# A chain of modulated 1-D convolutions on one core: a re-ordered prologue, edge stages in tiles of 64 columns, and the taps' copies divided between ScalarE and GpSimd

## Chip, core and metric

The kernel runs on one core of a Trainium2 chip. The metric is the device time in microseconds of one execution; of several runs the median counts.

## What is computed

Four layers follow each other on x of 32 samples, 64 channels and 1024 positions, in fp32, and x is added at the end. Each layer scales its 64 x 64 x 3 weights by a style vector of the sample, normalises them per output channel, and convolves: layer 0 plainly, layer 1 transposed with stride 2 and then blurred, layer 2 plainly, layer 3 blurred and then with stride 2.

```python
def _layer(x, style, w, b, mw, mb, typ):
    s = style @ mw.T + mb
    weight = SCALE * w * s[:, None, :, None]
    demod = lax.rsqrt(jnp.sum(weight * weight, axis=(2, 3)) + EPS)
    weight = weight * demod[:, :, None, None]
    ...
out = x
for i, typ in enumerate(('same', 'upsample', 'same', 'downsample')):
    out = _layer(out, style, weights[i], biases[i], mod_w[i], mod_b[i], typ)
x = x + out
```

## The kernel before

The engines' programs are written out by hand, each with its own order; semaphores join them. Samples are taken in 16 pairs, one sample in partitions 0 to 63 and one in 64 to 127.

The layers are not run one by one. Layer 0 is computed by itself for the even and the odd positions (layer0_even into p_le, layer0_odd into p_lo). Layers 1 to 3 are first composed into one set of taps per sample: make_A scales layer 3's taps, compose_R multiplies by layer 2's (V_st), compose_H by layer 1's with the blur (F_st). ScalarE and VectorE bring the result to Hw (evac_H, sum_taps), sum_blocks adds sums of neighbouring taps, and place_H copies the taps of each sample to the other half of the partitions, where the products need them too. product_2, product_1, product_1_mid and product_3 then apply the taps to u (layer 0's output and differences of it, make_diffs) and to uu (second differences, make_uu). VectorE puts the products together (add_parts makes s_sb, add_mid e_sb, finish z_sb) and adds x (add_x).

The outermost positions of all 32 samples go through the layers one after the other, in four small steps: edge_x0, edge_y, edge_z and edge_out on TensorE, each scaled by VectorE out of bank p_m2 (counted by e_read) and offset by GpSimd (finish_x0, finish_y, finish_z, finish_out). put_edges writes the results to the output tiles.

**The main loop** on TensorE runs over the pairs. Turn p holds layer 0 of pair p + 1 (for pair 1 in the prologue), compose_R(p + 2), product_2(p), product_1(p), compose_H(p + 2), product_1_mid(p) and product_3(p). Where they fall due, edge_y, edge_z and edge_out stand at the end of turns 0, 1 and 2, behind a wait for s_sb, since they write the bank that add_parts reads.

**The prologue** computes the style vectors, the squared weights' sums (wsum) and from both the normalisation (dt, then sqrt on ScalarE, then demodulation on VectorE in three parts), makes layer 2's transposed taps (w2T), layer 3's (G_mv, o_st by oT) and layer 1's (FT, then F_st). GpSimd waits for e2, one of the normalised vectors, and then makes prod, y_st and F_dup. F_dup is a second copy of three blocks of F_st, which the last six matmuls of compose_H(0) need:

```python
                if p == 0:
                    pe.wait_ge(made["F_dup"], 1)
                for c in range(3):
                    for s in range(2):
                        ins = part(p_Ho, 1, s, NF + c, 2, 1, c + 2, start=False, stop=(c == 2))
```

At the very start TensorE multiplies a zeroed tile four times (L420); nothing reads the result. The queue of SP holds all loads of x and all stores; LATE says in which turn the first store is issued, and between which pairs are stored at another place of the turn.

## Time and profile before

| | us |
|---|---|
| median of 3 runs (168.2 to 170.15) | 169.01 |
| the profiled execution | 168.33 |
| its span, first to last instruction | 166.5 |
| TensorE busy | 158.8 |
| VectorE busy | 131.8 |
| GpSimd busy | 94.4 |
| ScalarE busy | 56.4 |

The time of an execution holds the span and 1.83 us around it. PE is TensorE's matmul stream, PEld its weight loads, DVE VectorE, ACT ScalarE, POOL GpSimd, SP the queue of DMAs. A fp32 matmul of the program appears as two passes and two weight loads. In the timeline rows "[idle before <-releaser]" tells how long the engine stood before the first of them and for whom; "issue" means that no releaser shows. Rows of a timeline merge instructions of one form that follow closely.

### The profile page before, as it was taken

The page shows a single profiled execution, that of the slowest core. Times are in us where ns is not written, and L with a number is a line of the kernel's source. Part 1 is how long each engine was busy: PE and PEld are TensorE (multiplying, and loading weights), DVE is VectorE, ACT ScalarE, POOL GpSimd, SP SyncE. Part 2 cuts the span into 40 slices and gives each one's busy share as a digit, 9 for nine tenths or more (in the row PEclk, how much of TensorE's full clock was granted, in tenths as well). Part 3 has the DMA queues.
Part 4 walks back from the last instruction along what each step waited for, and adds up shares of the span by engine and source line. Part 5 has one row for each costly group of instructions (what it writes and reads, how often), then busy time and mean ns, then how long its engine had stood idle before and what let it go on. Part 6 is the DMA issues. An engine that isn't in the chain of part 4 may idle for free. (4 is left out here: it accounts for less than half of the span.)

```text
span 166.5 us, 8946 instructions
## 1 busy us (share of the span) xinstructions
PE 158.8 (95%) x3975; PEld 146.1 (88%) x3975; DVE 131.8 (79%) x229; ACT 56.4 (34%) x127; POOL 94.4 (57%) x155
## 2 busy tenths in 40 slices
PE   7999999999999999999999999999999999999970
PEld 5687888959789789999899999999999999999960
DVE  7859877788868869778696969696979797969993
ACT  3245561323142332334251514243434334231120
POOL 7209908596493977456373829191919192837530
PEclk9959999999999999999999999999999999999998
DMA  4982000120302204335343445353634242030314
GB/s 119 274 212 14 2 4 4 55 79 4 125 8 65 68 4 126 130 130 190 105 183 118 182 133 186 129 193 111 213 110 145 88 143 101 7 126 4 132 74 180
DMA packets 13990, 17.81 MB, mean 107 GB/s; under 512 B 5216, under 2 KB 5760, under 8 KB 13952
## 3 DMA queue, kind: packets, MB, share of 16 engines
q1 hardware_dynamic: 13888, 17.22, 31.1%
q8 instruction: 31, 0.51, 1.4%
q14 instruction: 7, 0.06, 0.1%
q10 hardware_dynamic: 64, 0.02, 0.1%
HBM read 8.85 MB, written 8.39 MB: 104 GB/s over the span
## 5 line engine op out<-in xcount | busy, mean ns | idle before, releaser
L190 POOL TENSOR_TENSOR Hw<-Hw 128x192 f32<-128x192 f32 x15 | 9.0, 598 | 50.8 <-DVE Hw L885 50.8
L546 PE MATMUL p_m<-uu,Hw 64*64 64x128 f32 x992 | 31.6, 269 | 0.0
L546 PEld LDWEIGHTS p_m<-uu,Hw 64*64 64x64 f32 x992 | 29.4, 132 | 0.1
L466 PE MATMUL p_lo<-xin,w0s 64*64 64x259 f32 x384 | 27.7, 406 | 0.1
L309 POOL COPY Hw<-Hw 64x896 f32<-64x896 f32 x15 | 25.8, 1722 | 1.0
L466 PE MATMUL p_le<-xin,w0s 64*64 64x260 f32 x384 | 26.3, 389 | 0.0
L511 PE MATMUL p_le<-R_sb,F_st 64*64 64x128 f32 (+2 forms) x768 | 25.8, 266 | 0.3 <-issue 0.3
L536 PE MATMUL p_m<-u,Hw 64*64 64x256 f32 x384 | 25.4, 375 | 0.0
L896 DVE TENSOR_TENSOR uu<-u 128x516 f32<-128x516 f32 x32 | 24.3, 796 | 1.4
L911 DVE TENSOR_TENSOR e_sb<-p_lo,s_sb 128x512 f32<-128x512 f32 x16 | 11.1, 696 | 16.8 <-PE p_lo L546 16.6
L511 PEld LDWEIGHTS p_le<-R_sb,F_st 64*64 64x64 f32 x768 | 23.3, 133 | 1.1 <-issue 0.9
L878 DVE TENSOR_TENSOR u<-p_le,u 128x1036 f32<-128x1036 f32 x16 | 19.8, 1237 | 5.3 <-PE p_le L466 5.2
L741 ACT ACTIVATE u<-p_lo 128x518 f32<-128x518 f32 x16 | 9.6, 603 | 39.8 <-PE p_lo L466 39.8
L466 PEld LDWEIGHTS p_lo<-xin,w0s 64*64 64x64 f32 x384 | 19.5, 137 | 3.4 <-issue 1.2
L466 PEld LDWEIGHTS p_le<-xin,w0s 64*64 64x64 f32 x384 | 20.2, 132 | 2.3
L536 PEld LDWEIGHTS p_m<-u,Hw 64*64 64x64 f32 x384 | 19.6, 132 | 0.3
L948 DVE SCALAR_TENSOR_TENSOR ot<-z_sb,pvec,xin 128x1018 f32<-128x1018 f32 x14 | 18.4, 1312 | 0.4
L747 ACT ACTIVATE Hw<-p_le,pvec 128x448 f32<-128x448 f32 x16 | 10.2, 637 | 23.4 <-PE p_le L511 23.4
L735 ACT ACTIVATE R_sb<-p_lo,vec 128x192 f32<-128x192 f32 x32 | 11.8, 419 | 17.3 <-PE p_lo L498 17.3
L311 POOL COPY Hw<-Hw 64x896 f32<-64x896 f32 x15 | 14.8, 989 | 0.9
L498 PE MATMUL p_lo<-A_sb,V_st 64*64 64x128 f32 (+1 forms) x384 | 13.0, 253 | 0.0
L498 PEld LDWEIGHTS p_lo<-A_sb,V_st 64*64 64x64 f32 x384 | 12.1, 133 | 0.9
(140 smaller groups left out, 217.8 us busy)
## 6 DMA issues: line engine op xcount, KB each, us to landing
xin<-in_x_dram SPq DMA_DIRECT2D x32, 256.0 KB, 3.3
out_dram<-ot SPq DMA_DIRECT2D x32, 256.0 KB, 2.4
wn<-in_L_cond_weights_dram SPq DMA_DIRECT2D x1, 192.0 KB, 3.5
mwn<-in_L_cond_mod_w_dram SPq DMA_DIRECT2D x1, 128.0 KB, 2.2
xe<-in_x_dram SPq DMA_DIRECT2D x2, 56.0 KB, 7.7
cn<-in_cond_dram ACTq DMA_DIRECT2D x1, 16.0 KB, 2.0
bn<-in_L_cond_mod_b_dram ACTq DMA_DIRECT2D x1, 1.0 KB
bn<-in_L_cond_biases_dram ACTq DMA_DIRECT2D x1, 1.0 KB
```

The source lines that it names most:

```text
L309: pool.tensor_copy(w[C:P, 1], w[0:C, 0]).then_inc(H_placed, 1)
L311: pool.tensor_copy(w[0:C, 1], w[C:P, 0]).then_inc(H_placed, 1)
L466: ins = pe.matmul(bank[h * C:(h + 1) * C, s, 0:n], w0s[p % 2][rows, k, :], xin[p % NX][rows, i0:i0 + 2 * n - 1:2], start=(k == 0), stop=(k ...
L498: ins = pe.matmul(p_R[h * C:(h + 1) * C, s, to * C:(to + n) * C], V_st[rows, K - 1 - b, :], A_sb[rows, blocks, :], start=(b == 0), stop=(b ...
L511: return pe.matmul(bank[s * C:(s + 1) * C, to * C:(to + n) * C], F_st[rows, f, :], R_sb[s][rows, a:a + n].rearrange("p a c -> p (a c)"), s ...
L536: ins = pe.matmul(bank(h)[s * C:(s + 1) * C], tap(p, h, s, blk), u[p % 2][h * C:(h + 1) * C, s, j, k:k + NM], start=(k == 0), stop=(k == l ...
L546: ins = pe.matmul(bank(h)[s * C:(s + 1) * C], tap(p, h, s, blk), moving(slice(h * C, (h + 1) * C), s, k), start=(k == 0), stop=(k == len(b ...
L735: act.activation(R_sb[s][:], p_R[:, s, 0:NR * C].rearrange("p (a c) -> p a c", c=C), ACT.Copy, scale=col(V_E1, p * 2 + s)).then_inc(R_evac, 1)
L878: dve.tensor_tensor(u[p % 2][:, :, 0:3:2, 0:NO], even, u[p % 2][:, :, 1, 0:NO].unsqueeze(2).to_broadcast([P, 2, 2, NO]), ALU.subtract)\
L896: dve.tensor_tensor(uu[p % 2][:, s], even, u[p % 2][:, s, 0:2, 1:NO:2].unsqueeze(2).to_broadcast([P, 2, 2, NQ + 1]), ALU.subtract).then_in ...
L911: dve.tensor_tensor(e_sb[:].rearrange("p h (j b) -> p h b j", b=2), p_lo[:, :, 2 * NQ:3 * NQ].unsqueeze(2).to_broadcast([P, 2, 2, NQ]), s_ ...
L948: dve.scalar_tensor_tensor(out=ot[p % NO_T][:, EDGE:L - EDGE].rearrange("p (h n) -> p h n", h=2), in0=z, scalar=pcol(W_D3, p), in1=xin[p % ...
```

## The change

- TensorE's four dummy matmuls and their tile are removed.
- In the prologue, layer0_odd(0) is divided into its three taps, with the transposes of wsum and the demodulation product between them. compose_R(0) comes behind FT, oT ahead of compose_H(0); w2T and yc come behind it. wsum's transposes go to p_le.
- VectorE sums the squared weights behind s0; make_diffs(0) comes ahead of demodulation(0, 2); demodulation(3, 4) and make_uu(0) come later.
- edge_y and edge_z are computed in tiles of 64 columns, edge_z in two steps without the blocks that hold zeros. edge_y and edge_out stand ahead of product_1_mid of turns 0 and 1, edge_z between layer0_odd(2) and layer0_even(2). GpSimd's and VectorE's edge steps move with them.
- Of the two copies of the taps across the partitions GpSimd keeps the first sample's; ScalarE makes the second's (cross_H), one turn later.
- LATE is 2, so that the stores begin in turn 1; only pair 1 is stored between.

```diff
-    LATE = 4
+    LATE = 2
...
                 pool.wait_ge(H_sums, 3 * (p + 1))
                 pool.tensor_copy(w[C:P, 1], w[0:C, 0]).then_inc(H_placed, 1)
-                pool.wait_ge(H_placed, 2 * p - 1)
-                pool.tensor_copy(w[0:C, 1], w[C:P, 0]).then_inc(H_placed, 1)
-                pool.wait_ge(H_placed, 2 * p)
+                pool.wait_ge(H_placed, p)
 
             for p in range(-1, PAIRS):
                 if p == 0:
                     finish_x0()
-                if p == 1:
                     finish_y()
-                if p == 2:
+                if p == LATE - 1:
                     finish_z()
-                if p == LATE - 1:
                     finish_out()
...
-            between = (1, 4, 7)
+            between = (1,)
...
-            pe.wait_ge(warm_made, 1)
-            for _ in range(4):
-                pe.matmul(p_le[:, 1, 0:256], pe_warm[:, 0:P], pe_warm[:], start=True, stop=True)
...
-                    pe.wait_ge(H_placed, 2 * p)
+                    pe.wait_ge(H_placed, p)
+                    pe.wait_ge(H_crossed, p + 2)
...
                 for k, rows in ((0, P), (2, C)):
-                    c = 4 - 2 * k
-                    ins = pe.matmul(p_e[:, 0:2 * B * 5], y_st[0:rows, c:c + 2, :].rearrange("p a c -> p (a c)"),
-                                    x0e[0:rows, :, :, k:k + 5], start=(k == 0), stop=(k == 2))
+                    for h in range(2):
+                        ins = pe.matmul(p_e[h * C:(h + 1) * C, 0:2 * B * 5], y_st[0:rows, 4 - 2 * k + h, :],
+                                        x0e[0:rows, :, :, k:k + 5], start=(k == 0), stop=(k == 2),
+                                        skip_group_check=True)
                 ins.then_inc(put["ye"], 1)
+
+            def z_blocks(h, first):
+
+                return (1, slice(0, P)) if first else (0, slice(C, P)) if h == 0 else (2, slice(0, C))
 
             def edge_z():
                 pe.wait_ge(made["ye"], 2)
-                for k in range(3):
-                    ins = pe.matmul(p_e[:, 0:2 * B * 4], z_st[:, k, :], ye[:, :, :, k:k + 4],
-                                    start=(k == 0), stop=(k == 2))
+                pe.wait_ge(made["e_read"], 4)
+                for first in (True, False):
+                    for h in range(2):
+                        k, rows = z_blocks(h, first)
+                        ins = pe.matmul(p_e[h * C:(h + 1) * C, 0:2 * B * 4], z_st[rows, k, h * C:(h + 1) * C],
+                                        ye[rows, :, :, k:k + 4], start=first, stop=not first, skip_group_check=True)
                 ins.then_inc(put["ze"], 1)
...
+            layer0(0, p_lo, NO, 1, lo_done, [0])
+            pe.wait_ge(made["wsum"], 1)
+            for l in range(LAYERS):
+                ins = pe.transpose(p_le[0:C, 0, l * C:(l + 1) * C], wsum[:, l, :], ident[0:C, 0:C])
+            ins.then_inc(put["wsumT"], 1)
+            layer0(0, p_lo, NO, 1, lo_done, [1])
+            pe.wait_ge(copied["wsumT"], 1)
+            pe.wait_ge(made["style2"], 1)
...
+            ins.then_inc(put["demod"], 1)
+            layer0(0, p_lo, NO, 1, lo_done, [2])
             layer0(0, p_le, NE, 0, le_done)
-            pe.wait_ge(copied["V_st"], 2)
-            compose_R(0)
...
             blurred_taps(1, p_m2[:, 1], cid2, NF).then_inc(put["FT"], 1)
+            pe.wait_ge(copied["V_st"], 2)
+            compose_R(0)
+            pe.wait_ge(copied["G_mv"], 1)
+            blurred_taps(3, b_m13[1], cid1, 3).then_inc(put["oT"], 1)
+            pe.wait_ge(copied["F_st"], 1)
+            compose_H(0)
             taps_transposed(2, b_m13[0], 256).then_inc(put["w2T"], 1)
+            compose_R(1)
...
                     layer0_odd(p + 1)
+                    if p == 1:
+                        edge_z()
                     layer0_even(p + 1)
...
-                if p < 4:
-                    pe.wait_ge(made["e_read"], 2 * (p + 1))
+                if p < 3:
+                    pe.wait_ge(made["e_read"], (2, 6, 8)[p])
...
-                product_1_mid(p)
-                product_3(p)
-                if p < 3:
+                if p < 2:
                     pe.wait_ge(s_made, p + 1)
                 if p == 0:
                     edge_y()
                 if p == 1:
-                    edge_z()
-                if p == 2:
                     edge_out()
+                product_1_mid(p)
+                product_3(p)
...
+            def cross_H(p):
+
+                act.wait_ge(H_sums, 3 * (p + 1))
+                act.activation(Hw[p % NW][0:C, 1], Hw[p % NW][C:P, 0], ACT.Copy).then_inc(H_crossed, 1)
...
                     evac_odd(p + 1)
+                if p + 1 < PAIRS:
+                    cross_H(p + 1)
                 if p + 2 < PAIRS:
                     scale_w0(p + 2)
...
-            demodulation(0, 2)
             make_diffs(0)
...
-            make_uu(0)
-            demodulation(3, 4)
...
+            demodulation(3, 4)
...
             edge_x0()
+            make_uu(0)
```

**Place one, the start of TensorE's prologue.** L401, L444, L448 and L455 transpose layer 0's taps, transpose wsum, transpose layer 3's taps and make the demodulation product; L466 is layer 0. Before:

```order
L401 MATMUL p_m<-ident,wn 64x64 x3
L444 MATMUL p_lo<-ident,wsum 64x64 x4
L448 MATMUL p_m<-ident,wn 64x64 x3
L455 MATMUL p_m<-style,wsumT 64x32 x4
L466 MATMUL p_lo<-xin,w0s 64x259 x12
L466 MATMUL p_le<-xin,w0s 64x260 x12
L498 MATMUL p_lo<-A_sb,V_st 64x128
```

Now (L395, L432, L624, L630 and L443 are the same in the new numbering, L404 is FT):

```order
L395 MATMUL p_m<-ident,wn 64x64 x3
L432 MATMUL p_m<-ident,wn 64x64 x3
L443 MATMUL p_lo<-xin,w0s 64x259 x4
L624 MATMUL p_le<-ident,wsum 64x64 x4
L443 MATMUL p_lo<-xin,w0s 64x259 x4
L630 MATMUL p_m<-style,wsumT 64x32 x4
L443 MATMUL p_lo<-xin,w0s 64x259 x4
L443 MATMUL p_le<-xin,w0s 64x260 x12
L404 MATMUL p_m<-cid,wn 64x320 x6
```

The sums' transposes and the demodulation product have moved from ahead of layer 0 to between its thirds, and FT to directly behind it.

**Place two, VectorE around the first turn.** From the last steps of the c vector on (L885 is sum_taps, L878 is make_diffs, L896 make_uu, L903 add_parts, L911 add_mid). Before:

```order
L836 SCALAR_TENSOR_TENSOR pvec<-dt_,dm 64x16 x2
L827 TENSOR_TENSOR zc<-p_m,vec 128x32
L827 TENSOR_TENSOR zc<-zc,vec 128x32
L885 SCALAR_TENSOR_TENSOR Hw<-p_le,pvec,Hw 128x320
L827 TENSOR_TENSOR x0e<-p_m,vec 64x32x6 x2
L836 SCALAR_TENSOR_TENSOR pvec<-pvec,biases,p_m 64x16 x2
L878 TENSOR_TENSOR u<-p_le,u 128x2x2x259
L896 TENSOR_TENSOR uu<-u 128x516 x2
L903 TENSOR_TENSOR s_sb<-p_m,t_sb 128x2x2x128
L911 TENSOR_TENSOR e_sb<-p_lo,s_sb 128x2x2x128
```

Now:

```order
L846 SCALAR_TENSOR_TENSOR pvec<-dt_,dm 64x16 x2
L837 TENSOR_TENSOR zc<-p_m,vec 128x32
L837 TENSOR_TENSOR zc<-zc,vec 128x32
L893 SCALAR_TENSOR_TENSOR Hw<-p_le,pvec,Hw 128x320
L837 TENSOR_TENSOR x0e<-p_m,vec 64x32x6 x2
L904 TENSOR_TENSOR uu<-u 128x516 x2
L846 SCALAR_TENSOR_TENSOR pvec<-pvec,biases,p_m 64x16 x2
L886 TENSOR_TENSOR u<-p_le,u 128x2x2x259
L904 TENSOR_TENSOR uu<-u 128x516 x2
L911 TENSOR_TENSOR s_sb<-p_m,t_sb 128x2x2x128
L837 TENSOR_TENSOR ye<-p_m,vec 128x32x5 x2
L919 TENSOR_TENSOR e_sb<-p_lo,s_sb 128x2x2x128
```

make_uu(0) stands between edge_x0's scaling and the c vector, and edge_y's scaling ahead of add_mid.

**Place three, TensorE at the end of turn 0.** L546 with p_lo is product_1_mid, L536 product_3, L610 edge_y. Before:

```order
L511 MATMUL p_le<-R_sb,F_st 64x64 x6
L546 MATMUL p_lo<-u,Hw 64x128 x8
L536 MATMUL p_m<-u,Hw 64x256 x12
L610 MATMUL p_m<-x0e,y_st 128x320 x2
L466 MATMUL p_lo<-xin,w0s 64x259 x12
L466 MATMUL p_le<-xin,w0s 64x260 x12
```

Now (L524, L514, L589, with L604 edge_z):

```order
L489 MATMUL p_le<-R_sb,F_st 64x64 x6
L589 MATMUL p_m<-x0e,y_st 64x320 x4
L524 MATMUL p_lo<-u,Hw 64x128 x8
L514 MATMUL p_m<-u,Hw 64x256 x12
L443 MATMUL p_lo<-xin,w0s 64x259 x12
L604 MATMUL p_m<-ye,z_st 64x256 x4
L443 MATMUL p_le<-xin,w0s 64x260 x12
```

edge_y has moved ahead of product_1_mid, and edge_z, from turn 1's end, between the two parts of layer 0.

## Rows read from the trace of the kernel before

**Rows 1.** The page: busy time by engine; TensorE's granted clock in 40 slices.
```profile
PE 158.8 (95%) x3975; PEld 146.1 (88%) x3975; DVE 131.8 (79%) x229; ACT 56.4 (34%) x127; POOL 94.4 (57%) x155
...
PEclk9959999999999999999999999999999999999998
```

**Rows 2.** Windows by turn: length; busy of PE, PEld, DVE, ACT, POOL; clock, DMA, GB/s.
```profile
27.57:37.79 10.22, 10.22 (x252) 8.10 (x248) 8.09 (x12) 3.14 (x7) 7.80 (x12) 1.00 0.16 55
37.79:48.04 10.25, 10.25 (x256) 8.48 (x251) 7.47 (x12) 3.15 (x7) 6.68 (x10) 1.00 0.17 54
48.04:57.49 9.45, 9.45 (x262) 7.99 (x258) 8.06 (x12) 3.14 (x7) 6.19 (x10) 1.00 0.19 60
57.49:75.69 18.20, 17.85 (x491) 17.25 (x486) 14.16 (x19) 6.29 (x14) 11.78 (x21) 1.00 0.31 104
127.80:136.39 8.59, 8.59 (x249) 8.47 (x244) 6.98 (x10) 3.14 (x7) 4.85 (x8) 1.00 0.37 127
```

**Rows 3.** Timeline of TensorE's matmuls, 0 to 28: start, duration, line, operation, tiles.
```profile
1.19 3.78 PE L420 MATMUL p_le<-pe_warm 128*128 128x256 f32 x8 [1.19 <-DVE pe_warm L838]
...
8.64 0.95 PE L455 MATMUL p_m<-style,wsumT 64*64 64x32 f32 x7 [0.15 <-ACT wsumT L701]
...
9.51 2.71 PE L466 MATMUL p_lo<-xin,w0s 64*64 64x259 f32 x21
...
25.68 1.61 PE L466 MATMUL p_le<-xin,w0s 64*64 64x260 f32 x24
```

**Rows 4.** Timeline of VectorE, 0 to 28, and one row of ScalarE.
```profile
5.72 0.94 DVE L856 TENSOR_REDUCE wsum<-wsq 64x256 f32<-64x768 f32 x1
...
7.73 0.36 DVE L831 TENSOR_SCALAR pvec<-style 64x16 f32<-64x16 f32 x2
...
16.67 1.38 DVE L896 TENSOR_TENSOR uu<-u 128x516 f32<-128x516 f32 x2
...
20.20 0.39 DVE L827 TENSOR_TENSOR yc<-p_m,vec 64x32 f32<-64x32 f32 x2
...
23.24 0.37 DVE L836 SCALAR_TENSOR_TENSOR pvec<-dt_,dm 64x16 f32<-64x16 f32 x2
...
8.49 0.45 ACT L725 ACTIVATE w0s<-w0T,pvec 128x192 f32<-128x192 f32 x1
```

**Rows 5.** Timeline of GpSimd, 0 to 28.
```profile
6.73 0.43 POOL L218 COPY V_st<-wn 64x192 f32<-64x192 f32 x1 [2.82 <-DVE wsum L856]
...
12.22 2.06 POOL L229 TENSOR_TENSOR prod<-wn,coef 64x256 f32<-64x256 f32 x3 [4.57 <-DVE pvec L827]
...
16.78 0.73 POOL L235 COPY y_st<-y_st 64x128 f32<-64x128 f32 x1
...
17.45 0.81 POOL L238 COPY F_st<-F_st 64x192 f32<-64x192 f32 x1
```

**Rows 6.** Timeline of TensorE's weight loads, 0 to 28.
```profile
17.24 1.38 PEld L511 LDWEIGHTS p_le<-R_sb,F_st 64*64 64x64 f32 x41
...
20.44 1.16 PEld L466 LDWEIGHTS p_lo<-xin,w0s 64*64 64x64 f32 x24 [0.38 <-issue]
...
27.57 0.49 PEld L546 LDWEIGHTS p_m<-u,Hw 64*64 64x64 f32 x16
```

**Rows 7.** Timeline of the first turn: VectorE's s_sb, and edge_y's first loads.
```profile
30.26 0.68 DVE L903 TENSOR_TENSOR s_sb<-p_m,t_sb 128x512 f32<-128x512 f32 x1
...
33.07 0.30 PEld L610 LDWEIGHTS p_m<-x0e,y_st 128*128 128x128 f32 x2 [0.38 <-issue]
```

**Rows 8.** Timeline of the third turn: edge_out's weight loads.
```profile
53.56 0.54 PEld L626 LDWEIGHTS p_m<-ze,o_st 128*64 128x64 f32 x12 [0.39 <-issue]
```

**Rows 9.** Timeline of ScalarE: a tap copy in the prologue, R in a late turn.
```profile
22.77 0.95 ACT L786 ACTIVATE Hw<-Hw 64x896 f32<-64x896 f32 x1
...
136.91 0.73 ACT L735 ACTIVATE R_sb<-p_lo,vec 128x192 f32<-128x192 f32 x2 [1.00 <-PE p_lo L498]
```

**Rows 10.** Timeline of GpSimd, third turn's end: finish_out's sums.
```profile
58.48 2.10 POOL L293 TENSOR_TENSOR oe<-oe,xe 64x96 f32<-64x96 f32 x2
```

More of the change, by code:

```diff
@@ L440, in _ @@
             taps_transposed(0, b_m13[0], 0).then_inc(put["w0T"], 1)
-            pe.wait_ge(made["wsum"], 1)
-            for l in range(LAYERS):
-                ins = pe.transpose(p_lo[0:C, 0, l * C:(l + 1) * C], wsum[:, l, :], ident[0:C, 0:C])
-            ins.then_inc(put["wsumT"], 1)
             for a in range(K):
@@ L450, in _, with layer0 @@
             ins.then_inc(put["GT"], 1)
-            pe.wait_ge(copied["wsumT"], 1)
-            pe.wait_ge(made["style2"], 1)
-            for l in range(LAYERS):
-                ins = pe.matmul(p_m2[0:C, 0, 256 + l * B:256 + (l + 1) * B], wsumT[:, l], style2[:, l, :],
-                                start=True, stop=True)
-            ins.then_inc(put["demod"], 1)
-            def layer0(p, bank, n, first, done):
-                for k in range(K):
+            def layer0(p, bank, n, first, done, ks=range(K)):
+                for k in ks:
                     for s in range(2):
@@ L657, in _ @@
             pe.wait_ge(copied["w2T"], 1)
-            for k in range(3):
-                ins = pe.matmul(p_m13[:, 0, 0, 0:B], z_st[:, k, :], yc[:], start=(k == 0), stop=(k == 2))
+            for first in (True, False):
+                for h in range(2):
+                    k, rows = z_blocks(h, first)
+                    ins = pe.matmul(p_m13[h * C:(h + 1) * C, 0, 0, 0:B], z_st[rows, k, h * C:(h + 1) * C], yc[rows],
+                                    start=first, stop=not first, skip_group_check=True)
             ins.then_inc(put["zc"], 1)
@@ L1049, in _ @@
                 add_parts(p)
+                if p == 0:
+                    edge_y()
+                if p == 1:
+                    edge_out()
                 add_mid(p)
```

58 lines of the change are left out of this document (25 added, 33 removed).

## The prediction, made blind

> **What bounds the kernel now.** I read the page's busy shares first: TensorE is busy for 158.8 of 166.5 us, and no other engine passes 132 [rows 1]. So only two things can move the end: what TensorE has to do, and when it has to stand still. Then I cut the span into turns. A turn is the time from the first product of one pair of samples (product_2) to that of the next, and I took its borders from TensorE's weight loads. The late turn, 127.80 to 136.39, is 8.59 us long and has no gap. The first three take 10.22, 10.25 and 9.45, and the fourth and fifth together 18.20 [rows 2]. Ahead of the first turn lie 27.57 us of prologue [rows 6]. The reader is to see three stretches: the prologue, which the change re-orders; three turns that carry the edge stages, together 1.63 + 1.66 + 0.86 = 4.15 us over the late turn; and about eleven more turns that are full of matmuls. In the last I expect nothing to move, so I look for the answer in the first 60 us.
>
> The sum is made against the profiled execution: span 166.5 and 1.83 around it, 168.33 in all, 0.68 under the median of 169.01.
>
> **The start of the prologue.** Removed are four dummy matmuls, which hold TensorE until 1.19 + 3.78 = 4.97 [rows 3]. The style product, needed by the first taps, waits behind them. On VectorE the sum of squared weights (wsum, 0.94) and style2 (0.33, by where pvec starts) move behind the s0 vector, which now ends at 7.73 + 0.36 = 8.09 [rows 4]. Without both it ends near 6.85. ScalarE's w0s copy (0.45, now done at 8.94 [rows 4]) is then done near 7.4. So the first layer-0 matmul can start near 7.45, where it starts at 9.30 now: **a head start of 1.85 us**.
>
> It is not kept. The change puts the transposes of wsum and the demodulation product between the thirds of layer0_odd(0). In the third slice of the PEclk row, from 8.3 to 12.5, the granted clock is mostly at its lower level, 1.2 GHz [rows 1], and 21 passes take 2.71 us there against 1.61 for 24 at 2.4 GHz [rows 3]; at some 0.108 us a pass two thirds are 1.7 us. For 7.45 to 8.3 I assume the lower level too. With the four transposes between them (0.3), the demodulation product starts at 7.45 + 1.7 + 0.3 = 9.5, and it started at 8.64 [rows 3]. All that follows from it, dt, the square root, e2, comes **0.85 later**. If the clock were at its upper level there, it would be 0.0; if the product took longer behind the longer queue, 1.2. I take 0.85, since the profile has the low clock in most of this stretch.
>
> **What waits for e2.** GpSimd does. It idles 4.57 us for e2 and then runs one chain: prod, y_st, a copy, and last F_dup, which ends at 17.45 + 0.81 = 18.26 [rows 5]. The last twelve passes of compose_H(0) need F_dup. Now compose_H(0)'s loads end at 17.24 + 1.38 = 18.62 with no gap for it [rows 6]. Afterwards the chain starts at 13.05. It would end at 19.1 if it were as long as now; but the two copies at its end take 0.73 and 0.81 beside VectorE's uu (16.67 to 18.05), while a copy as large as the second takes 0.43 alone [rows 4, 5]. The change takes make_uu(0) away from there, so I take 0.35 + 0.43: F_dup at 18.35, bounds 18.3 and 19.1. TensorE, with its head start, reaches compose_H(0) near 16.1 and stands about 1.3 us in the middle of it. compose_H(0) ends near 18.65, **as it does now**. The head start has become a wait.
>
> On the shared port the Trainium skill says the same in general: "SBUF — State Buffer", section "Who interferes with whom", has GpSimd and VectorE arbitrate for one port pair as an exclusive lock that the loser waits out. The long copies here agree (0.81 against 0.43 [rows 5]).
>
> **From compose_H(0) to the first product.** Behind it now come w2T (0.7), compose_R(1) (0.6) and yc (0.5); before, compose_R(1) and oT (1.0), the last of which moves ahead into the wait. The odd part of layer 0 for pair 1 needs R's evacuation, 0.3 + 0.75 behind compose_R(1). So it starts at 18.65 + 0.7 + 0.6 + 1.05 + 0.1 = 21.1 and it started at 20.44 [rows 6]: +0.65. On VectorE the demodulation of layer 3 (four steps, 1.05) now stands between the first taps and zc. From yc to the end of the W_C steps its queue takes 3.41 now (20.20 to 23.61 [rows 4]); from yc at 20.7 it runs 3.4 + 1.05 to 25.15, zc is made at 25.6, and the product oc starts at 25.65, 0.45 later than now. From there to the first product everything is as before. **First product at 28.0: +0.45.** The bounds are 0 (no wait for zc) and +1.25 (F_dup at 19.1).
>
> **make_uu(0)**, two instructions and 1.38 us [rows 4], moves from 16.67, where VectorE had room, to a place behind x0e, where it has none. Behind it are queued c, make_diffs(1), make_uu(1) and add_parts(0): 26.9 + 1.45 + 0.5 + 1.3 + 1.6 + 0.7 puts s_sb's end at 32.45, that is 4.45 behind the first product. Now it ends at 30.26 + 0.68 = 30.94, 3.37 behind it [rows 7]. And the one who waits for s_sb has moved up: edge_y stands ahead of product_1_mid, at 3.5 behind the first product, because it writes the bank that add_parts reads. **A wait of 0.95 us**; bounds 0 and 1.5. Nothing else is in TensorE's queue that could go ahead.
>
> **The edges.** A pass of layer 0 gives the stream's price: 24 passes, four tiles at once, in 1.16 us is 0.20 a slot of 259 columns [rows 6], so 0.25 for 320. edge_y has four slots before and after (the two column halves go side by side): 1.0. What goes is a switch of tile form: the weight loads stand 0.38 at the first [rows 7] and about as long at the others. Behind the 0.95 wait the first costs nothing, so edge_y costs 1.1 against 1.63. edge_z has six slots of 256 columns now and four afterwards: 0.8 and one 0.39 in front, 1.3 against 1.66. edge_out is not changed and keeps its switch of 0.39 [rows 8]: 1.0 against 0.86. Together 3.4 against 4.15: **-0.75**.
>
> The Trainium skill has the switch too: "TensorEngine Tiling (Array Packing)", section "Key Properties", says that a change of tiling mode drains the engine. By that rule and by the rows edge_y loses one of three switches.
>
> **The taps' copy.** GpSimd loses one of two copies per turn. TensorE doesn't wait for them, since they are made a turn and more ahead. ScalarE gets it: 0.95 us [rows 9]. It stands between the odd evacuation and w0s, in front of the evacuation of R, where ScalarE idles 1.00 us in a late turn [rows 9]. It fits, with 0.05 to spare, and behind that compose_H has another 1.05 until it needs R. **Zero**, as long as that cover holds; with the cover gone, a late R would cost up to 0.1 a turn. LATE = 2 starts the stores two turns earlier; the last store still waits for the last turn's output. Zero.
>
> **Sum:** 168.33 + 0.45 + 0.95 - 0.75 = **169.0**. The 0.68 by which the median is higher I leave out: the fourth and fifth turn carry some 0.5 us each over the late one ((18.20 - 2 x 8.59) / 2 [rows 2]), for which I have no cause, and a shifted instruction stream may lose or keep these. The two are of one size and opposite in sign.
>
> **The rivals.**
> *The head start is kept (167.0).* GpSimd's chain and VectorE's queue turn out shorter than I have them, for the port is less fought over: then compose_H(0) ends 1.2 earlier and s_sb is in time, 169.0 - 1.2 - 0.95 = 166.9. For it: the copies' 0.81 against 0.43. Against: prod and y_st are 4.5 us of the chain and show no such stretch. It decides at e2 before 12.2. Chance 0.20.
> *GpSimd's backlog in turn 1 (171.2), slower.* finish_z and finish_out, spread over three turns before, now both stand ahead of sum_blocks(3). finish_out's sums took 2.10 us beside VectorE [rows 10]; I counted on 0.6. With 1.5 more, ScalarE's cross_H(3), which now has the evacuation of R behind it, waits for the sums, and compose_H(4) waits for R: 0.8 in turn 2. The same port makes ye late for edge_z, now at turn 0's end: 1.4. 169.0 + 2.2 = 171.2. It decides when sum_blocks(3) ends later than 0.7 us behind the odd evacuation. Chance 0.18.
> *The two slow turns go (167.9).* 0.5 + 0.5 less. Chance 0.12.
> *The clock (170.2).* With no dummy matmuls TensorE idles at the start, and the lower level could last past 12 us, into the blurred taps and compose_R(0): 2.71 against 1.61 for a block like layer 0's [rows 3], +1.2. Against: TensorE then waits for F_dup, which hides it. Chance 0.06. The Trainium skill, "TensorE: Matmul & The Clock Gate", section "Why this matters for your kernels", advises to keep TensorE busy for full clock, which speaks against taking the dummies out; how the clock takes it no row here shows.
>
> **How the numbers follow.** The forecast, 169.0, has what is left, 0.44. About 1% (1.7 us) is what a measurement of this kernel can tell from no change. Under 167.3: the first rival and a little of the third, 0.22. Over 170.7: the second and some of the fourth, 0.22. Between: 0.56. The range leaves the outer halves of the first two rivals out: 167.0 to 171.2 holds all, so 167.1 to 171.1.
>
> **What would show it.** First layer-0 matmul near 7.45. A gap of over 1 us within compose_H(0), ended by GpSimd's F_dup. First product at 28.0. edge_y waiting about 1 us for s_sb. First to fourth product in about 11.8, 9.6 and 8.6 us. Late turns of 8.6. The forecast is wrong if compose_H(0) shows no gap, or if a late turn's length has changed, for then the taps' copy has a cost or a worth that I don't see.

## The result and the profile after

The changed kernel is slower: 171.04 us (170.73 to 171.35, 4 runs) beside 168.6 for the kernel before on the same chip, a ratio of 1.0135, 95% interval 1.0092 to 1.0179 (it is estimated over the runs; the two medians alone give 1.0144). Measured a second time it was 1.0162 (1.0122 to 1.0202). I had forecast no change. The measured median lies just inside the range of the forecast (167.1 to 171.1), but the kernel did change, and it became slower. The profiled execution took 171.35, with a span of 169.6 in place of 166.5. Two of the profiles used below, those of vector_order and turns_no_dummies, are of slow executions, over 1.5% longer than the fastest of their kernel.

The page of the changed kernel, busy shares and clock:

```profile
PE 158.2 (93%) x3975; PEld 146.4 (86%) x3975; DVE 132.7 (78%) x228; ACT 70.9 (42%) x142; POOL 74.1 (44%) x140
PEclk9999997899999999999999999999999999999997
```

TensorE has the same work as before [rows 1] in a span that is 3.1 us longer. ScalarE and GpSimd have changed places (56.4 and 94.4 us before), as the change says. The low clock stands in another slice.

Windows by turn of the changed kernel, the columns as in [rows 2]; the first begins with the first product:

```profile
31.08:42.11 11.03, 11.03 (x259) 8.80 (x255) 8.00 (x13) 3.84 (x9) 6.55 (x13) 0.99 0.15 51
42.11:51.92 9.81, 9.70 (x266) 8.00 (x261) 8.56 (x12) 3.46 (x8) 6.57 (x14) 1.00 0.20 57
51.92:60.80 8.88, 8.75 (x249) 8.39 (x245) 6.90 (x10) 4.86 (x9) 4.66 (x9) 1.00 0.42 150
60.80:78.21 17.41, 17.41 (x486) 17.16 (x481) 13.61 (x19) 8.09 (x17) 7.03 (x13) 1.00 0.40 140
130.98:139.58 8.60, 8.60 (x251) 8.55 (x247) 6.86 (x10) 4.08 (x9) 3.58 (x7) 1.00 0.39 125
```

The reader is to see two things. The late turn has its length (8.60, before 8.59), so the taps' copy on ScalarE costs nothing there. And the first three turns together, 29.72 us, are even 0.20 shorter than before (29.92). The loss lies ahead of them: the first product starts at 31.08 instead of 27.57, **3.51 us later**, where I had 0.45.

TensorE's matmuls in that prologue (start, duration, line, operation):

```profile
8.04 1.14 PE L443 MATMUL p_lo<-xin,w0s 64*64 64x259 f32 x8 [0.61 <-ACT w0s L727]
...
10.59 0.90 PE L630 MATMUL p_m<-style,wsumT 64*64 64x32 f32 x7
...
12.12 2.60 PE L443 MATMUL p_le<-xin,w0s 64*64 64x260 f32 x24
...
27.14 0.54 PE L671 MATMUL p_m<-zc,o_st 128*64 128x32 f32 x12 [1.10 <-DVE zc L837]
27.70 2.83 PE L443 MATMUL p_le<-xin,w0s 64*64 64x260 f32 x24
```

And its weight loads around compose_H(0), with what they wait for:

```profile
17.84 1.21 PEld L489 LDWEIGHTS p_le<-R_sb,F_st 64*64 64x64 f32 x36 [0.30 <-issue]
19.22 0.31 PEld L489 LDWEIGHTS p_le<-R_sb,F_st 64*64 64x64 f32 x8 [0.16 <-POOL F_st L236]
```

Layer 0 does start 1.26 sooner (8.04, before 9.30). The demodulation product starts at 10.59, 1.95 later than before. compose_H(0) is reached at 17.84 and not at 16.1, and waits for F_dup only 0.16. The offset product oc (L671) is 1.93 later, after an idle 1.10 that ends with VectorE's zc. In the kernel before, it had no such wait:

```profile
25.21 0.54 PE L666 MATMUL p_m<-zc,o_st 128*64 128x32 f32 x12
```

Then layer0_even(1), 1.61 before, takes 2.83 at a granted clock of 0.50, the lower level, 1.2 GHz, which lasts in this execution from 27.8 to 31.2.

So three suspects stood side by side: the late demodulation product, VectorE's order ahead of zc, and the clock (with the dummy matmuls gone).

### The profile page after: what moved, and what is told of

It reads as the page before. It is cut to its first block and busy times, and to the rows that moved or that the text cites. A ratio compares the mean times of both kernels' runs of the same rounds, so it can differ in the third digit from the quotient of the medians.

```text
span 169.6 us, 8957 instructions
## 1 busy us (share of the span) xinstructions
PE 158.2 (93%) x3975; PEld 146.4 (86%) x3975; DVE 132.7 (78%) x228; ACT 70.9 (42%) x142; POOL 74.1 (44%) x140
## 3 DMA queue, kind: packets, MB, share of 16 engines
HBM read 8.85 MB, written 8.39 MB: 102 GB/s over the span
## 5 line engine op out<-in xcount | busy, mean ns | idle before, releaser
L524 PE MATMUL p_m<-uu,Hw 64*64 64x128 f32 x992 | 32.0, 268 | 0.0
L443 PE MATMUL p_lo<-xin,w0s 64*64 64x259 f32 x384 | 29.1, 406 | 1.1 <-ACT w0s L727 0.6
L524 PEld LDWEIGHTS p_m<-uu,Hw 64*64 64x64 f32 x992 | 30.0, 132 | 0.0
L443 PE MATMUL p_le<-xin,w0s 64*64 64x260 f32 x384 | 29.6, 416 | 0.0
L514 PE MATMUL p_m<-u,Hw 64*64 64x256 f32 x384 | 26.1, 376 | 0.0
L443 PEld LDWEIGHTS p_le<-xin,w0s 64*64 64x64 f32 x384 | 22.8, 141 | 2.2
L904 DVE TENSOR_TENSOR uu<-u 128x516 f32<-128x516 f32 x32 | 22.7, 754 | 1.4
L307 POOL COPY Hw<-Hw 64x896 f32<-64x896 f32 x15 | 22.8, 1519 | 0.9
L443 PEld LDWEIGHTS p_lo<-xin,w0s 64*64 64x64 f32 x384 | 19.9, 136 | 3.1 <-ACT w0s L727 0.8
L514 PEld LDWEIGHTS p_m<-u,Hw 64*64 64x64 f32 x384 | 19.5, 132 | 0.8 <-issue 0.2
L956 DVE SCALAR_TENSOR_TENSOR ot<-z_sb,pvec,xin 128x1018 f32<-128x1018 f32 x14 | 19.8, 1412 | 0.5
L749 ACT ACTIVATE Hw<-p_le,pvec 128x448 f32<-128x448 f32 x16 | 10.2, 636 | 21.8 <-PE p_le L489 21.8
L792 ACT ACTIVATE Hw<-Hw 64x896 f32<-64x896 f32 x16 | 15.2, 951 | 7.5 <-POOL Hw L192 7.2
L476 PE MATMUL p_lo<-A_sb,V_st 64*64 64x128 f32 (+1 forms) x384 | 15.0, 261 | 0.0
L476 PEld LDWEIGHTS p_lo<-A_sb,V_st 64*64 64x64 f32 x384 | 13.7, 138 | 0.7
L524 PE MATMUL p_lo<-u,Hw 64*64 64x128 f32 x256 | 12.9, 277 | 0.0
```

The costliest lines, as they stand in the source:

```text
L307: pool.tensor_copy(w[C:P, 1], w[0:C, 0]).then_inc(H_placed, 1)
L443: ins = pe.matmul(bank[h * C:(h + 1) * C, s, 0:n], w0s[p % 2][rows, k, :], xin[p % NX][rows, i0:i0 + 2 * n - 1:2], start=(k == 0), stop=(k ...
L476: ins = pe.matmul(p_R[h * C:(h + 1) * C, s, to * C:(to + n) * C], V_st[rows, K - 1 - b, :], A_sb[rows, blocks, :], start=(b == 0), stop=(b ...
L514: ins = pe.matmul(bank(h)[s * C:(s + 1) * C], tap(p, h, s, blk), u[p % 2][h * C:(h + 1) * C, s, j, k:k + NM], start=(k == 0), stop=(k == l ...
L524: ins = pe.matmul(bank(h)[s * C:(s + 1) * C], tap(p, h, s, blk), moving(slice(h * C, (h + 1) * C), s, k), start=(k == 0), stop=(k == len(b ...
L749: act.activation(Hw[p % NW][:, 0, 0:NH], p_H[:, 0:NH * C].rearrange("p (a c) -> p a c", c=C), ACT.Copy, scale=pcol(W_A0, p)).then_inc(H_ev ...
```

## The experiments

Every kernel is compared with the kernel before on the same chip. "First product" and "turn 1" are starts of product_2 of the first and second pair by the matmuls of the timeline (27.67 and 37.90 before; the weight loads, by which the prediction counts, are 0.1 to 0.2 sooner).

| Kernel | ratio to before, 95% | first product | turn 0 | turn 1 starts |
|---|---|---|---|---|
| changed kernel | 1.0135 [1.0092, 1.0179] | 31.26 | 10.92 | 42.18 |
| the same, again | 1.0162 [1.0122, 1.0202] | 29.81 | 11.55 | 41.36 |
| turns_only | 0.9981 [0.9944, 1.0018] | 28.08 | 10.93 | 39.01 |
| prologue_only | 1.0119 [1.0060, 1.0179] | 29.62 | 10.25 | 39.87 |
| dummies_back | 1.0208 [1.0174, 1.0242] | 30.66 | 11.65 | 42.31 |
| demod_early | 1.0087 [1.0045, 1.0130] | 28.85 | 11.55 | 40.40 |
| no_dummies | 0.9977 [0.9937, 1.0017] | 28.11 | 10.19 | 38.30 |
| late_demod_product | 1.0157 [1.0100, 1.0214] | 30.37 | 10.20 | 40.57 |
| composes_order | 1.0000 [0.9965, 1.0035] | 28.48 | 10.21 | 38.69 |
| vector_order | 1.0068 [1.0028, 1.0109] | | | |
| demod_product_back | 1.0078 [1.0044, 1.0112] | 28.89 | 11.55 | 40.44 |
| turns_no_dummies | 0.9957 [0.9921, 0.9993] | 27.36 | 10.93 | 38.29 |
| turns_composes_no_dummies | 0.9936 [0.9903, 0.9969] | 27.51 | 10.92 | 38.43 |
| the same, again | 0.9939 [0.9903, 0.9975] | 27.43 | 10.92 | 38.35 |
| uu_early | 1.0118 [1.0066, 1.0169] | 30.14 | 10.92 | 41.06 |
| uu_early_also | 1.0030 [0.9997, 1.0062] | 28.96 | 10.92 | 39.88 |

vector_order's times are left out, since its profile has a low clock at 20 to 24 us (0.54 and 0.61 in the two halves). The starts in the table are of one execution each, and executions differ ahead of the first product too: VectorE begins the squares of the weights, which need their load, at 4.58 in the first profile of the changed kernel and at 6.07 in demod_product_back. Where the demodulation product stands early, dt follows that start one for one: it begins 4.28 or 4.29 behind it in all five such profiles without dummies.

### Which half: turns or prologue

turns_only takes the kernel before and gives it the turns of the change:

```diff
 # on the kernel before; prologue's order and dummies stay
-    LATE = 4
+    LATE = 2
+                if p + 1 < PAIRS:
+                    cross_H(p + 1)          # ScalarE
 # edge_y, edge_z, zc in tiles of 64 columns; edge_y, edge_out ahead of product_1_mid,
 # edge_z between layer0_odd(2) and layer0_even(2); the product of yc in the prologue in these tiles too
```

> The kernel before with the turns' part of the change alone (edge tiles of 64 columns and their places, the taps' copies shared by ScalarE and GpSimd, LATE = 2, the stores' order); its prologue's order and dummy matmuls stay. My theory, that the whole loss is made in the prologue: the turns give back what the traces of before and after show for them, 0.4 to 0.8 us, so 0.3% to 0.5% faster than before, with the first product at 27.6 us. Rival, that the turns lose too and the prologue's loss is smaller than the traces say: 1 us or more slower than before.

prologue_only is the other half of the diff.

> The changed prologue alone (its order and no dummy matmuls), with the turns of before. My theory: first product at 31.1 us as in the changed kernel, and a time 3 to 3.5 us over before, 2% slower. Rival, that the late first product is partly taken up by slack in the turns of before (waits of the first turns that become shorter): under 2 us slower.

The turns alone cannot be told from no change (0.9981), the prologue alone has the loss (1.0119). The size that I had for prologue_only, 2%, was too high: its first product came at 29.62, not 31.1, and in its profile no low clock stands there. Its turn 0 takes 10.25, as before (10.23), so the longer turn 0 of the changed kernel's second profile (11.55) needs both halves; more on it below.

### The clock

dummies_back puts these lines into the changed kernel (with the declarations of the tile and its semaphore):

```diff
+            pe.wait_ge(warm_made, 1)
+            for _ in range(4):
+                pe.matmul(p_le[:, 1, 0:256], pe_warm[:, 0:P], pe_warm[:], start=True, stop=True)
+            dve.memset(pe_warm[:], 0.0).then_inc(warm_made, 1)
```

> The changed kernel with the four dummy matmuls and their zeroed tile put back. Theory 1, that TensorE's idle 1.1 us ahead of the offset product is what drops the clock for layer0_even(1) and compose_R(2): the dip stays at 27.7 us, the time within 0.5 us of the changed kernel. Theory 2, that the dummy matmuls decide where the dip falls: it goes back to 8.6 to 11.8 us, layer0_even(1) takes 1.6 us in place of 2.8, and the time is 1 to 2 us under the changed kernel.

> The changed kernel itself once more, beside the others, for a second profile. Theory 1, that the low clock at 27.8 to 31.2 us belongs to this kernel (TensorE's idle 1.1 us ahead of it): it is there again, first product near 31.2 us. Theory 2, that the low stretch falls where it likes from execution to execution: it stands elsewhere or is missing, and the first product comes at 29.6 us, as in the kernel with this prologue and the old turns. Time 1.0% to 1.6% over before in either case.

Both of my theories of dummies_back fell. The low stretch was back at 9 to 16 us, but the kernel was not faster than the changed one: 1.0208, above it. And the changed kernel's second profile has no low stretch. Its clock row, its wait at oc and layer0_even(1):

```profile
PEclk9999999999999999999999999999999999999999
...
27.30 0.54 PE L671 MATMUL p_m<-zc,o_st 128*64 128x32 f32 x12 [1.11 <-DVE zc L837]
27.85 1.61 PE L443 MATMUL p_le<-xin,w0s 64*64 64x260 f32 x24
29.26 0.75 PE L476 MATMUL p_lo<-A_sb,V_st 64*64 64x128 f32 x24
29.81 0.67 PE L524 MATMUL p_m<-u,Hw 64*64 64x128 f32 x16
```

The idle 1.1 us ahead of oc is there, the clock stays up, layer0_even(1) takes 1.61, and the first product comes 1.45 sooner. Yet span (169.6) and time (171.35) are those of the first profile: turn 0 takes 11.55 in place of 10.92, and turns 3 to 5 lose the rest (27.66 in place of 26.84). So the low stretch lengthened that one execution up to the second turn by 0.82 (42.18 against 41.36), but the loss is there without it. Nor do the executions order by their clock: of the second measurement's six, one took 172.21 us at a mean clock of 0.981, and two took 173.05 and 170.82 at 0.999.

### Part by part

The prologue's re-ordering falls into four parts; each was made alone on the kernel before.

> The kernel before without its four dummy matmuls and their zeroed tile, nothing else. Theory 1, that they cost more than they give: the style transposes start at 3.1 us (when mwn has landed) in place of 4.9, layer 0 starts 1 us or more sooner, and the time is 0.5 to 1 us under before. Theory 2, that they bring TensorE to its fast rate sooner: layer0_even(0), 1.65 us for 24 matmuls before, takes 2.4 to 2.7, what the earlier start won is lost there, and the time is within 0.5 us of before or above it.

> The kernel before with one part of the changed prologue: the transposes of wsum behind the first third of layer0_odd(0), the demodulation product behind its second third, wsum itself behind style on VectorE, wsumT's copy behind G_mv's on ScalarE. Dummies, compositions and VectorE's later order stay. My theory: e2 is ready 0.9 to 1.3 us later (12.1 us before), the first product 0.7 to 1.2 us later, the time 0.7 to 1.2 us over before. Rival, that slack ahead of compose_H(0) takes it up: within 0.4 us of before.

> The kernel before with TensorE's and ScalarE's new order of the compositions alone (FT ahead of compose_R(0), oT ahead of compose_H(0), compose_H(0) ahead of w2T and yc, evac_odd(0) ahead of A_sb(0)). My theory: no change, within 0.5 us; the first product between 27.4 and 28.2 us. Rival, that R_sb(0) behind F_st, and oT ahead of it, delay compose_H(0) by 0.5 us or more and this reaches the first product: 0.6 to 1 us slower.

> The kernel before with VectorE's new order alone: make_diffs(0) ahead of demodulation(0, 2), demodulation(3, 4) behind the sums of the taps and ahead of zc, make_uu(0) behind edge_x0. My theory: zc is ready 0.8 to 1.3 us later than before (25.2 us), TensorE waits 0.7 to 1.2 us at the offset product, and s_sb of turn 0 comes later as well since make_uu(1) stands behind make_uu(0): 0.8 to 1.5 us slower. Rival, that make_uu(0) moved away lets the taps' sums start as much sooner, so zc comes when it came: within 0.4 us of before.

The edit of no_dummies is that of dummies_back in reverse. composes_order on TensorE (ScalarE's copies follow it):

```diff
-            compose_R(0)
             (FT)
+            compose_R(0)
+            (oT)
+            compose_H(0)
             (w2T)
+            compose_R(1)
             (yc)
-            compose_H(0)
-            compose_R(1)
-            (oT)
```

The edit of late_demod_product (with wsum behind style on VectorE and wsumT's copy behind G_mv's on ScalarE):

```diff
-            layer0_odd(0)
+            layer0(0, p_lo, NO, 1, lo_done, [0])
+            (transposes of wsum)
+            layer0(0, p_lo, NO, 1, lo_done, [1])
+            (demodulation product)
+            layer0(0, p_lo, NO, 1, lo_done, [2])
```

and of vector_order:

```diff
+            make_diffs(0)
             demodulation(0, 2)
-            make_diffs(0)
             ...
-            make_uu(0)
-            demodulation(3, 4)
             ...
             tt(vec[:, V_A0, 0:B], dm[:, 1, :], dm[:, 0, :], ALU.mult)
+            demodulation(3, 4)
             ...
             edge_x0()
+            make_uu(0)
```

Removing the dummies and re-ordering the compositions each change nothing that can be measured. Of the two theories of no_dummies the second had the time right, within 0.5 us. The first transposes did start at 3.07, but in its profile the weights' load came late (the squares began at 5.89 in place of 4.73), TensorE stood 1.03 us for wsum, and layer 0 started at 9.85, not before the old 9.30; layer0_even(0) took 2.21. **The late demodulation product costs 1.57% by itself**, more than twice what I expected of it. TensorE and VectorE in late_demod_product:

```profile
8.85 1.14 PE L454 MATMUL p_lo<-xin,w0s 64*64 64x259 f32 x8 [0.72 <-ACT w0s L726]
9.92 0.63 PE L626 MATMUL p_le<-ident,wsum 64*64 64x64 f32 x4
10.48 1.14 PE L454 MATMUL p_lo<-xin,w0s 64*64 64x259 f32 x8
11.40 0.90 PE L632 MATMUL p_m<-style,wsumT 64*64 64x32 f32 x7
```

```profile
12.44 0.60 DVE L836 TENSOR_SCALAR dt_<-p_m 64x128 f32<-64x128 f32 x2 [3.29 <-PE p_m L632]
```

VectorE idles 3.29 us for the product, and dt is begun at 12.44, 2.71 later than in the kernel before (9.73); the first product is 2.70 later. What is moved arrives one for one at the end. There was no slack to take it up, for TensorE already waited for the end of that chain: the last wait ahead of compose_H(0) is for the vector of yc, 0.55 in the kernel before and 0.70 here.

```profile
16.81 0.62 PE L643 MATMUL p_m<-vec,wn 64*64 64x32 f32 x5 [0.55 <-DVE vec L831]
```

It costs more here than within the change, where the first product came 1.45 later for it (28.96 in uu_early_also, 27.51 in turns_composes_no_dummies, both below). 0.81 of that difference is the start of layer 0, 8.85 behind the dummies and 8.04 without. dummies_back has both, the dummies and the late product (which starts at 11.35), and the highest ratio of all, though its interval overlaps the changed kernel's. So the dummies look harmless only where wsum is what the product waits for.

**VectorE's order costs 0.68% (0.28% to 1.09%) alone**, but not where I had expected it. TensorE did not wait for zc; the wait was at yc, whose vector is made behind make_diffs(0) now:

```profile
18.65 0.62 PE L643 MATMUL p_m<-vec,wn 64*64 64x32 f32 x5 [1.32 <-DVE vec L831]
```

In the kernel before that wait is 0.55. From dt's start, yc comes 8.11 later here and 7.08 later in the kernel before: 1.03 more. In the changed kernel yc stands behind compose_H(0), so this wait isn't there; the parts act differently alone and together. That asked for the reverse: each part taken out of the change.

### What the change loses without each part

> The changed kernel with the demodulation product back ahead of layer 0 (wsum, its transposes, its copy and the product at their old places); the rest of the change stays. My theory, that this part alone carries the loss (it cost 1.57% when it was made alone): e2 is made 1.5 to 2 us sooner than in the changed kernel, the first product comes at 28.5 to 29.5 us, and the time is 0.4% under to 0.3% over before. Rival, that GpSimd's chain and VectorE's queue in front of zc hold the first product where it is: 1.0% over before, as the changed kernel.

> The changed kernel with demodulation(3, 4) alone moved back ahead of sum_taps(0) on VectorE, into its idle 0.95 us. My theory: the product with z's offset is scaled 1 us sooner, TensorE's wait at the offset product falls from 1.1 us to 0.2 or less, and without that idle the clock does not drop at 27.7 us: first product 2 to 3 us sooner, time 2 to 2.8 us under the changed kernel. Rival, that the clock drops whatever that wait is (a sparse stretch of matmuls before it is enough): only the wait is saved, 0.5 to 1 us.

> The changed kernel with make_uu(0) alone moved back ahead of sum_taps(0) on VectorE. My theory: GpSimd's four sums for pair 1 take 1.65 us in place of 2.6, since no make_uu(0) runs beside them, so R_sb(2) is there when compose_H(2) comes: its wait of 0.6 us at the weight loads is gone and turn 0 takes 10.9 us in place of 11.55; the wait at the offset product stays at 1.1 us or more. Rival, that the stretch in GpSimd's sums does not come from make_uu(0): turn 0 stays at 11.5 us.

> The changed kernel with make_uu(0) and demodulation(3, 4) both back ahead of sum_taps(0); the late demodulation product stays. If the two losses add up: no wait at the offset product, turn 0 at 10.9 us, second turn's start 1.4 to 1.7 us sooner than in the changed kernel (41.4 us), and the time 0.4% to 0.8% over before. Rival, that VectorE's two steps ahead of sum_taps(0) push the sums of pair 0 back as far as they were won: no more than 0.5 us gained.

The edits are one part of the diff undone (demod_product_back) and one or two lines of VectorE's queue moved:

```diff
 # uu_early_also; demod_early moves the second alone, uu_early the first
+            make_uu(0)
+            demodulation(3, 4)
             ts(vec[:, V_SB1, 0:B], style[:, 2, :], bias[:, 1:2], 2.0, ALU.mult, ALU.mult)
             sum_taps(0)
```

demod_product_back came out at 1.0078, not within 0.3% of before: I had put the whole loss on that product, and the rival (VectorE's queue in front of zc holds the first product) was half right. With e2 early, TensorE still waits 1.11 us at oc, as in the changed kernel:

```profile
26.37 0.54 PE L667 MATMUL p_m<-zc,o_st 128*64 128x32 f32 x12 [1.11 <-DVE zc L834]
```

and its queue on VectorE shows why, from the sums of the first taps to zc without a gap:

```profile
21.67 0.65 DVE L191 TENSOR_TENSOR Hw<-Hw 128x64 f32<-128x64 f32 x1
22.24 0.67 DVE L192 TENSOR_TENSOR Hw<-Hw 128x64 f32<-128x64 f32 x1
...
23.95 0.35 DVE L997 RECIPROCAL dr<-dq 128x32 f32<-128x32 f32 x1
...
25.50 0.36 DVE L843 SCALAR_TENSOR_TENSOR pvec<-dt_,dm 64x16 f32<-64x16 f32 x2
25.90 0.19 DVE L834 TENSOR_TENSOR zc<-p_m,vec 128x32 f32<-128x32 f32 x1
```

demodulation(3, 4) fills 23.95 to 25.01. The two small sums ahead take 0.65 and 0.67 where they took 0.21 each before. GpSimd's two multiplications for xse now run beside them (the second row); before, they had ended at 20.83, just ahead of the sums at 20.89:

```profile
20.01 1.59 POOL L241 COPY z_st<-w2T 64x64 f32<-64x64 f32 x6 [2.11 <-ACT w2T L702]
21.57 1.25 POOL L246 TENSOR_TENSOR xse<-xe,style 64x256 f32<-64x256 f32 x2
```

It is xse and not the copies to z_st: the two larger sums at 21.16 and 21.43, beside the copies, take 0.35 and 0.32 (0.35 and 0.28 before). In demod_early the queue is shifted, and the sums at 22.51 and 23.15, beside xse, take 0.71 and 0.65, but the last, at 23.72, takes 0.21 again: xse ends at 23.71. The long sums come with the new order of the compositions, not with VectorE's: composes_order and the two profiles of the mended version below have them too (0.64 to 0.67), and there they cost nothing that can be measured.

```profile
21.36 0.65 DVE L191 TENSOR_TENSOR Hw<-Hw 128x64 f32<-128x64 f32 x1
```

Moved back (demod_early), the wait at oc falls from 1.11 to 0.22, the second turn starts at 40.40 instead of 41.36, and the ratio is 1.0087. That is 0.5% to 0.75% below the changed kernel, about 0.8 to 1.3 us: nearer to the rival's size than to mine, though no low clock shows in its profile.

Then turn 0: 11.55 us where TensorE is not slowed. It waits for R at compose_H(2), in the changed kernel's second profile:

```profile
32.60 1.34 PEld L489 LDWEIGHTS p_le<-R_sb,F_st 64*64 64x64 f32 x48 [0.61 <-issue]
```

Back from there: ScalarE's cross_H(1) in front of that evacuation waits 4.62 us for GpSimd's sums of pair 1, and these run beside VectorE's make_uu(0). In prologue_only the sums are as long (0.94 and 0.77), but no cross_H stands in front of R's evacuation there, and turn 0 has its old length. GpSimd's sums in that profile, and then in uu_early, where make_uu(0) is gone from there:

```profile
27.78 0.59 POOL L188 TENSOR_TENSOR Hw<-Hw 128x192 f32<-128x192 f32 x1 [4.03 <-DVE Hw L893]
28.34 0.94 POOL L189 TENSOR_TENSOR Hw<-Hw 128x128 f32<-128x128 f32 x1
29.24 0.77 POOL L191 TENSOR_TENSOR Hw<-Hw 128x64 f32<-128x64 f32 x1
29.97 0.32 POOL L192 TENSOR_TENSOR Hw<-Hw 128x64 f32<-128x64 f32 x1
```

```profile
28.11 0.59 POOL L188 TENSOR_TENSOR Hw<-Hw 128x192 f32<-128x192 f32 x1 [4.04 <-DVE Hw L893]
28.66 0.45 POOL L189 TENSOR_TENSOR Hw<-Hw 128x128 f32<-128x128 f32 x1
29.08 0.32 POOL L191 TENSOR_TENSOR Hw<-Hw 128x64 f32<-128x64 f32 x1
29.36 0.32 POOL L192 TENSOR_TENSOR Hw<-Hw 128x64 f32<-128x64 f32 x1
```

The sums take 2.51 us beside make_uu(0) and 1.57 without it (27.78 to 30.29, 28.11 to 29.68). With make_uu(0) early, the wait for R is gone and turn 0 is 10.92 in uu_early. This was expected and held. The time of uu_early, 1.0118, is too near the changed kernel's for a verdict by itself. With both steps moved (uu_early_also) the first product comes 0.85 sooner than in the changed kernel's second profile and turn 0 is 0.63 shorter: 1.48 us at the second turn's start, as I had expected for two losses that add up. The ratio, 1.0030, is a little under what I had expected. The wait at oc, however, did not go away:

```profile
26.45 0.54 PE L671 MATMUL p_m<-zc,o_st 128*64 128x32 f32 x12 [0.59 <-DVE zc L837]
```

make_uu(0) and demodulation(3, 4) now stand ahead of the sums of pair 0, and VectorE comes to yc at 22.08 (21.26 and 21.41 in the changed kernel), so the rival was right in part. What is left of the loss here is the late product, with this wait behind it, and make_diffs(0), which still stands early.

### A version that beats both

> The kernel before with two parts: the turns' part of the change and no dummy matmuls. If the two small gains add up: 0.4% under before, and the interval leaves 0 out. Rival, that each was noise: ratio 1.000, the interval across 1.

> As the last, and the new order of the compositions and of ScalarE's copies as well (all of the change but the late demodulation product and VectorE's order). Theory: the order of the compositions is worth nothing, 0.4% under before. Rival: without the dummies TensorE reaches the compositions sooner, and having FT ahead of compose_R(0) then pays 0.3 to 0.6 us, 0.6% to 0.8% under before.

> The version with all of the change but the late demodulation product and VectorE's order, once more. If its gain is real, 0.4% to 0.9% under before again; if the first interval was luck, between 0.3% under and 0.3% over.

All of the change but the late demodulation product and VectorE's order is 0.64% faster than before, and 0.61% at the second measurement, with intervals that leave 1 out both times. No single part of it could be told from nothing; two of them together (turns_no_dummies, 0.9957) just could. In its profile oc starts at 25.00 straight behind the edge product, and turn 0 has no wait for R. There is no slack left at oc, for zc is made at 24.94:

```profile
25.00 0.54 PE L667 MATMUL p_m<-zc,o_st 128*64 128x32 f32 x12
25.55 1.61 PE L455 MATMUL p_le<-xin,w0s 64*64 64x260 f32 x24
26.96 0.76 PE L487 MATMUL p_lo<-A_sb,V_st 64*64 64x128 f32 x24
27.51 0.67 PE L535 MATMUL p_m<-u,Hw 64*64 64x128 f32 x16
```

From this version the losses can be read in order: with VectorE's order added (demod_product_back) the second turn starts 2.0 us later (38.43 to 40.44) and the ratio goes from 0.9936 to 1.0078. Of the 2.0, oc has 1.37: 1.06 in VectorE's queue from yc to zc, which is demodulation(3, 4), and 0.31 ahead of yc, which may come from the later load of the weights in that profile. The longer turn 0 has 0.63. With the late product as well (the changed kernel) it starts at 41.36 and the ratio is 1.0135 to 1.0162. With the late product alone added (uu_early_also, whose make_diffs(0) also stands early), it is 1.0030.

## Why the prediction was wrong

**The step that failed** is "compose_H(0) ends near 18.65, **as it does now**. The head start has become a wait." It didn't become a wait, it was used up: the gap that was to show within compose_H(0) is 0.16 in the first profile and missing in the second, and the prediction names its absence as a sign of being wrong. In the changed kernel compose_H(0) ended near 19.6, 0.9 later than before (the last loads end at 19.64 and 18.74; the 18.62 of the prediction is the end of 41 of the 48). Its parts:

- *The start of layer 0*, 7.45 predicted, was 8.04. I had followed the s0 vector, which was done at 7.00 (6.85 predicted). But w0s also needs the copies of the first taps, which ScalarE makes behind their transposes, and these ended at 7.50. The product of the styles, ahead of the transposes, took 1.06 in place of 0.65, and the transposes 0.90 in place of 0.74.

```profile
6.83 0.67 ACT L706 ACTIVATE w0T<-p_m 64x192 f32<-64x192 f32 x2 [2.30 <-PE p_m L395]
```

- *The demodulation product* "comes 0.85 later" was 1.95: 0.59 from that start, and 0.50 more since two thirds of layer0_odd(0) and the four transposes took 2.55 and not 2.05. I had priced the transposes at 0.3; they take 0.56 there. My bound of 1.2 was too low.
- *"TensorE reaches compose_H(0) near 16.1"* was 17.84 and 18.27 in the two profiles. The prediction gives no terms for the 16.1. Besides the later start and the 0.50, layer0_even(0) took 2.60 and 2.99 in place of 1.65. So F_dup, which I had counted on as the wait (19.16 measured, 18.35 predicted, since e2 came 1.9 later and not 0.85), cost 0.16. The two short copies in GpSimd's chain were right, and even shorter: 0.28 and 0.34 for my 0.35 and 0.43.

**The term of zc** was named rightly and mis-sized. I had oc 0.45 later; it was 1.93, 1.48 more. 0.56 of that is yc, which VectorE began at 21.26 and not at 20.7, since compose_H(0) ended later. The other 0.92 is VectorE's queue from yc to the end of the W_C steps, 5.37 long where I had 3.4 + 1.05: demodulation(3, 4) took its 1.05, and two sums beside GpSimd took 0.9 more, which I had not seen. I did not follow who waits for w2T, which had moved: GpSimd's copies to z_st stand behind it and xse behind them, and xse came down on these sums. The prediction speaks of VectorE and GpSimd stretching each other, but in another place.

**make_uu(0)** does cost a wait in turn 0, 0.6 where I had 0.95, but I named the wrong waiter, and it costs that only together with the taps' copy, which I had at zero. s_sb was in time at edge_y (done 4.16 behind the first product in the second profile, with TensorE itself 0.6 late). The wait came by way of GpSimd's sums, ScalarE's cross_H(1) and R_sb(2). The rival "GpSimd's backlog" had this very chain, in turn 2, where it showed as 0.34 of a wait in the first profile. That its time, 171.2, is so near the measured 171.04 is chance: most of the loss is made ahead of the first product.

**The edges** gave back less than 0.75. In the mended version's second profile the first three turns take 29.64 in place of 29.92: 0.28. edge_y kept a gap of 0.49, edge_z has two (0.41 and 0.38) where I had one. The Trainium skill's rule, "TensorEngine Tiling (Array Packing)", section "Key Properties", that a change of tiling mode drains the engine, fits these gaps of 0.38 to 0.49 in the weight loads.

**Right** were the taps' copy in a late turn (zero: 8.60), and that the dummies are worth little either way. LATE (zero) was never run alone; turns_only, which holds it, shows no change. **The clock** as a rival ("the lower level could last past 12 us") was half right: matmuls were slow past 12 us, while the granted clock read 1.00.

All in all: predicted +0.45 +0.95 -0.75, measured about +2.1 (first product without a low clock, 29.70 by loads in place of 27.57: 2.13), +0.6 and -0.3, and another 0.5 in turns 3 to 5 of that profile (27.66 in place of 27.15), for which I have no cause. The largest error is the first product, 1.7 of 2.1 us; the edges erred by 0.45 in the same direction, and make_uu(0) by 0.35 in the other.

What stays open: why turns 3 to 5 take 8.6 in one execution and 9.0 to 9.7 in the next (turn 3 was 8.92 and 9.71 in two profiles of the same mended kernel), why single late turns take about 10.2 in two profiles (turn 9 of demod_early, turn 11 of turns_no_dummies), and when exactly TensorE's early matmuls become fast.

## What to carry to other kernels

Where the bounding engine already waits for the end of a chain, what is put in front of that chain arrives at the end: of 2.71 us all of it in one kernel here, of 1.92 in another 1.45. A head start at the queue's front is worth only as much as the slowest input's arrival leaves. Before moving a step, follow each of its readers to the next engine: here part of the harm was done by sums of GpSimd and VectorE that ran beside one another, two engines away from the lines that were moved, and only in those kernels whose queue had no room for them. And take a part's worth from kernels with and without it, in both directions; one profile with a low clock in a telling place nearly became the explanation.

## What the runs showed of the hardware

Early matmuls can take as long as at the lower clock level while the granted clock reads 1.00. Whether the record misses a low stretch there or something else slows them, these runs don't tell. In turns_only the windows from 8 to 12 us read 1.00, and yet:

```profile
10.33 2.83 PE L462 MATMUL p_lo<-xin,w0s 64*64 64x259 f32 x21
12.77 1.83 PE L462 MATMUL p_le<-xin,w0s 64*64 64x260 f32 x24
```

21 passes take 2.83, where 24 take 1.61 later. layer0_even(0) took from 1.58 (demod_product_back) to 2.99 (the changed kernel again), and 1.9 and 2.5 in two profiles of one kernel (turns_composes_no_dummies), so the end of the slow stretch moves between executions. Whether dummies bring it forward these runs don't settle: with them it took 1.65, 1.83 and 1.90, but also 2.94 and 2.99 (late_demod_product, composes_order and dummies_back, at a granted clock of 0.50), and without them anything from 1.58 to 2.99.

Some operations of GpSimd and VectorE are stretched two- to threefold when the other one's TENSOR_TENSOR works beside them: 0.45 to 0.94 and 0.32 to 0.77 on GpSimd beside make_uu(0), 0.21 to 0.65 on VectorE beside xse. Not all are: VectorE's sums beside GpSimd's copies to z_st kept 0.35 and 0.32, and ScalarE's copy of the taps took 0.95 in every one of these profiles.
